# An attention and routed-layer kernel: turning q and k on TensorE and VectorE instead of by DMA transposes

## The chip, the cores and the metric

The kernel runs on one core of a Trainium2 chip. The metric is device time in microseconds (us) of one execution of the whole kernel. Its engines are TensorE (matmuls and transposes, PE in the profile), VectorE (DVE), ScalarE (ACT), GpSimd (POOL) and SyncE (SP, which issues the DMA transfers). Each works through its own instructions in a fixed order and waits on semaphores for the others.

## The reference, cut to what matters

Sixteen sequences of 512 tokens with 128 features go through an attention layer, a layer norm, a routed layer that works on 63 chosen tokens of each sequence, and a second layer norm. The change touches the first part: q and k.

```python
x = (16, 512, 128)
def _L0_attn_ref(x, w_q, w_k, w_v, w_o):          # 16 heads of 8 features
    q = rms_norm(split_heads(x @ w_q.T))
    k = rms_norm(split_heads(x @ w_k.T))
    v = split_heads(x @ w_v.T)
    scores = jnp.einsum('bhqd,bhkd->bhqk', q, k) / jnp.sqrt(jnp.float32(dk))
    scores = jnp.tanh(scores / SOFTCAP) * SOFTCAP
    probs = jax.nn.softmax(where(causal, scores, -inf), axis=-1)
    y = jnp.einsum('bhqk,bhkd->bhqd', probs, v)
    return y.transpose(0, 2, 1, 3).reshape(B, S, D) @ w_o.T
x = _layernorm(x + _L0_attn_ref(x, ...))
x = _layernorm(x + _L0_ffn_ref(x, ...))           # top-k routing, attention with RoPE, gelu layer
```

## The kernel before

A batch is one sequence; the tokens lie in four tiles of 128. Batches go in pairs p (eight pairs); k is 0 or 1 for the first or second of a pair. The kernel is a software pipeline: iteration p holds the attention scores of pair p and, beside them, earlier stages of the next batches and later stages of the pairs before. An iteration has 16 slots of two halves. In each half TensorE first computes the scores of half a group (two heads), and then the side work that a hand-written table names for that half: PE_ORDER for TensorE, VE_ORDER for VectorE, POOL_ORDER, ACT_ORDER. An entry such as `prep.qk0/1@0` is the step qk0 of the track prep, for batch k = 1 of pair p + 0. The middle iterations are one hardware loop (iterations()).

The track prep makes q, k and v of a batch. x is transposed (xT), q and k come out of ps_a in two halves (qk0, qk1, lines 1161 and 776), then v (line 1168). VectorE normalizes q and k (roots, qkn line 797) and writes their f16 high parts to the tile st (hi, line 803); GpSimd writes the f16 low parts (lo, line 577). st then holds tokens in partitions and 4 x 8 numbers for each head in a row. The scores need it turned: 32 numbers of a head in partitions, tokens in the row. That is what turn() does on SP: for q and k one DMA transpose each from st into q_st and k_st (line 491). Each signals the semaphore turned; TensorE waits for it ahead of a batch's first scores (line 1116), and GpSimd before it overwrites st with the squares of the next batch (sq).

The probabilities: ScalarE takes tanh (line 655) and exp (line 667), GpSimd masks (line 562), TensorE multiplies with v (pv, line 1130, four steps pv.0 to pv.3 a batch), and ScalarE may write the next probabilities into a buffer only when pv has read it.

The track fin does the output projection and the layer norm, route, sel, att and late are the routed layer: R (line 1220) gathers mask rows, hn (line 1017) is the normalized input of the gelu layer, its transpose is line 1297 and w1 line 1303. PSUM: ps_s takes scores, ps_y the results of pv, ps_a (one bank of 2 KB a partition) all of prep, ps_m (one bank) all else. BANK_READ lists for each use of ps_a or ps_m the VectorE step that has to have read the bank before; TensorE waits for it. So uses of one bank never overlap: write, copy, write.

On VectorE the step hi of the very first batch is followed by setup_routed(), the setup of angles and router weights (lines 697 to 724), which needs three small TensorE matmuls and a sine on ScalarE.

SP's own order in an iteration: load x_res and x_in of coming batches, turn(p, 1), a load, the stores of pair p - 3, turn(p + 1, 0).

Of the kernel before, what the change touches and what calls it, by code (L numbers as in the profile page):

```python
# [46 lines left out]
def moments_of(tiles, tag=""):  # L47
# [27 lines left out]
    "prep": ["xT", "qk0", "qk1", "v"],  # L75
# [23 lines left out]
    ["att.oT@-2", "att.wo@-2"], ["att.h2T@-2"],  # L99
    [], ["att.w1@-2", "pv.1/0@0"],  # L100
# [161 lines left out]
def build(nc, x, w_q, w_k, w_v, w_o, amask, pos, router_w, router_b, wq, wk, wv, wo, w1, w2, ln1, ln2, out):  # L262
    ctx = ExitStack()
    with ctx:
# [51 lines left out]
        q_st = sb("q_st", [P, 2, NT, 4, P], F16)  # L316
        k_st = sb("k_st", [P, 2, NT, 4, P], F16)
# [771 lines left out]
        def _(t_):  # L1089
# [281 lines left out]
```

## Time and profile before

| | us |
|---|---|
| median of 3 runs | 953.16 |
| lowest, highest | 952.56, 954.25 |
| the profiled execution | 953.16 |
| its span in the trace | 951.4 |
| TensorE, VectorE busy | 731.0, 678.2 |
| ScalarE, GpSimd busy | 609.6, 407.3 |
| one pair of the steady loop | 105.6 |

The span is from the first to the last instruction that the trace has; what lies around it is 1.8 us. The median is over whole executions.

### The profile page before, as it was taken

What the parts mean: (1) busy time and instruction counts of PE and PEld (TensorE: products, weight loads), DVE (VectorE), ACT (ScalarE), POOL (GpSimd) and SP (SyncE); (2) the same over time, 40 slices, a digit from 0 to 9 for tenths busy, and PEclk for the clock granted to TensorE, in tenths of its full rate; (3) what the DMA queues carried; (4) which work ended last, traced back from release to release, by engine and by line L of the source; (5) the groups of instructions that cost most, each with busy time, mean ns of one, the idle gap of its engine ahead of it and who ended that gap; (6) DMA issues with size and microseconds to landing.
All of it is one profiled execution on the core that took longest, in us unless ns stands there. A gap on an engine that the chain in (4) does not pass through costs nothing.

```text
span 951.4 us, 15701 instructions
## 1 busy us (share of the span) xinstructions
PE 731.0 (77%) x4976; PEld 398.3 (42%) x4976; DVE 678.2 (71%) x2013; ACT 609.6 (64%) x403; POOL 407.3 (43%) x776
## 2 busy tenths in 40 slices
PE   3388698889698869888788969887889869854652
PEld 2134253534364435345453436344454435344332
DVE  3633558856878897877787787877787885757454
ACT  0298899867785977697667848597667967700000
POOL 4163535653545554443554254444464353502100
PEclk9988777977797969796798769796789968765655
DMA  5320203050304030201202030202111030000001
GB/s 166 78 56 1 56 12 67 2 146 10 67 1 100 13 71 19 56 13 24 64 7 61 1 89 0 55 12 47 31 28 28 12 67 1 1 0 23 0 1 44
DMA packets 96898, 36.40 MB, mean 38 GB/s; under 512 B 68018, under 2 KB 94146, under 8 KB 96834
## 3 DMA queue, kind: packets, MB, share of 16 engines
q1 hardware_dynamic: 96834, 35.67, 16.2%
q8 instruction: 25, 0.41, 0.2%
q14 instruction: 39, 0.32, 0.1%
HBM read 14.69 MB, written 4.19 MB: 20 GB/s over the span
## 4 chain that ended last, share of the span: by engine, by line
PE 46%; DVE 29%; issue 13%; ACT 7%; POOL 2%; DVEq 1%; DMA 1%; POOLq 0%; SPq 0%; ACTq 0%
PE ps_y L1130 10%; PE ps_s L1116 9%; PE ps_m L1220 5%; ACT pr L667 4%; PE ps_m L1137 4%; DVE junk L887 3%; ACT th L655 2%; PE ps_a L1168 2%; PE ps_a L1161 2%; PE ps_m L1319 2%; PE ps_m L1187 2%; PE ps_m L1205 2%; PE ps_m L1266 2%; PE ps_m L1280 2%; PE ps_m L1303 1%
## 5 line engine op out<-in xcount | busy, mean ns | idle before, releaser
L655 ACT ACTIVATE th<-ps_s 128x1024 f32<-128x1024 f32 (+1 forms) x256 | 308.8, 1236 | 155.3 <-PE ps_s L1116 149.8
L667 ACT ACTIVATE pr<-th 128x2560 f32<-128x2560 f32 x128 | 298.8, 2335 | 31.0 <-PE ps_y L1130 31.0
L1116 PE MATMUL ps_s<-q_st,k_st 32*128 32x128 f16 (+3 forms) x1024 | 209.8, 342 | 26.2 <-ACT th L655 22.0
L562 POOL TENSOR_SCALAR_AFFINE_SELECT pr<-pr 128x256 f32<-128x256 f32 (+2 forms) x512 | 194.7, 413 | 0.0
L1130 PE MATMUL ps_y<-pr,v_aug 128*32 128x512 f32 (+3 forms) x2048 | 178.2, 496 | 3.8 <-POOL pr L562 3.8
L1116 PEld LDWEIGHTS ps_s<-q_st,k_st 32*128 32x128 f16 x1024 | 84.6, 102 | 125.0 <-issue 60.5
L577 POOL TENSOR_TENSOR st<-qk,st 128x1024 f16<-128x1024 f32 x32 | 73.1, 2303 | 103.7 <-DVE st L803 103.7
L1130 PEld LDWEIGHTS ps_y<-pr,v_aug 128*32 128x32 f32 x2048 | 65.3, 121 | 114.2 <-issue 96.2
L620 POOL TENSOR_TENSOR pool_mark<-head_of 128x1 f32<-128x1 f32 x128 | 26.5, 207 | 187.5 <-ACT pr L667 187.3
L565 POOL TENSOR_TENSOR st<-qk 128x1024 f32<-128x1024 f32 x16 | 30.3, 1893 | 48.9 <-DVE qk L776 48.9
L887 DVE TENSOR_SCALAR_CACHE_REDUCE junk<-w_wide,x 128x512 f32<-128x512 f32 x64 | 47.7, 746 | 2.0
L1220 PE MATMUL ps_m<-masks,E 128*64 128x512 f32 x128 | 43.0, 834 | 7.6 <-DVE vv L960 7.6
L1161 PE MATMUL ps_a<-wT,xT 128*128 128x256 f32 x128 | 41.8, 455 | 8.9 <-DVE qk L776 7.9
L565 POOL TENSOR_TENSOR r<-x,rw_row 128x512 f32<-128x512 f32 x16 | 18.9, 1178 | 58.6 <-DVE x L863 58.6
L1297 PE MATMUL ps_m<-ident,hn 128*128 128x128 f32 x8 | 3.8, 472 | 51.3 <-DVE hn L1017 51.3
L641 ACT ACTIVATE hq<-hu 128x512 f32<-128x512 f32 x8 | 5.0, 630 | 56.9 <-POOL hu L565 56.9
L813 DVE COPY y_u<-ps_y 128x512 f32<-128x512 f32 x32 | 21.9, 684 | 25.3 <-PE ps_y L1130 25.2
L565 POOL TENSOR_TENSOR k_wide<-qkT,head_of 128x1024 f32<-128x1024 f32 x16 | 30.1, 1904 | 19.0 <-DVE qkT L966 19.0
L894 DVE SCALAR_TENSOR_TENSOR junk<-w_wide,x,later 128x512 f32<-128x512 f32 (+1 forms) x64 | 36.0, 562 | 2.0
L637 ACT ACTIVATE pm<-pm 128x1008 f32<-128x1008 f32 x8 | 8.4, 1044 | 42.3 <-DVE pm L979 42.3
L776 DVE COPY qk<-ps_a 128x512 f32<-128x512 f32 x32 | 22.0, 686 | 18.1 <-PE ps_a L1161 18.1
L882 DVE COPY w_wide<-ps_m 128x512 f32<-128x512 f32 x16 | 11.1, 691 | 32.1 <-PE ps_m L1137 24.7
(182 smaller groups left out, 1198.5 us busy)
## 6 DMA issues: line engine op xcount, KB each, us to landing
masks<-in_L_ffn_attention_mask SPq DMA_DIRECT2D x5, 1024.0 KB, 5.6
x_in<-in_L_attn_x SPq DMA_DIRECT2D x16, 256.0 KB, 3.0
x_res<-in_L_attn_x SPq DMA_DIRECT2D x16, 256.0 KB, 3.1
result<-y_out SPq DMA_DIRECT2D x16, 256.0 KB, 2.3
w_sb<-in_L_ffn_w SPq DMA_DIRECT2D x2, 256.0 KB
q_st<-st SPq DMA_TRANSPOSE x16, 4.5
k_st<-st SPq DMA_TRANSPOSE x16, 4.8
pr<-in_L_attn_w_q SPq DMA_DIRECT2D x1, 64.0 KB, 1.9
```

Of the source, the lines that this page charges most:

```text
L562: return nc.gpsimd.affine_select(out=buf, in_=buf, compare_op=ALU.is_ge, fill=0.0, base=0, pattern=[[0, n], [1, P]] if n > 1 else [[1, P]] ...
L565: mul = lambda out, a, b: nc.gpsimd.tensor_tensor(out, a, b, ALU.mult)
L577: pl["prep"].done(nc.gpsimd.tensor_tensor(lo_parts[s], qk_twice[s], hi_parts[s], ALU.subtract), f"lo_{part}", b)
L655: nc.scalar.activation(th[:, gi % 2, c0:c1], ps_s[:, c0:c1], ACT.Tanh, scale=1.0 / (QK_SCALE ** 2 * DH ** 0.5 * SOFTCAP))\
L667: nc.scalar.activation(pr[:, gi % 4, :], th[:, gi % 2, :], ACT.Exp, scale=SOFTCAP)\
L887: step(lambda: nc.vector.tensor_scalar(junk[:, :], w_wide[:, :], x1[:, k, c, D:D + 1], 0.0, ALU.is_ge, ALU.add, accum_out=cnt_ge[:, c:c + ...
L894: step(lambda: nc.vector.scalar_tensor_tensor(junk[:, 0:n], w_wide[:, P * c:], x1[:, k, c, D:D + 1], later[:, 0:n], ALU.is_equal, ALU.mult ...
L1116: last = mm(ps_s[:, c:c + S - P * kb], k_st[32 * j:32 * j + 32, k, kb, g, :], q_st[32 * j:32 * j + 32, k, kb:NT, g, :], start=True, stop=True)
L1130: last = mm(ps_y[32 * j:32 * j + 32, P * kb:S], v_aug[:, k, kb, h, :], pr[:, gi % 4, c:c + S - P * kb], start=(q % 2 == 0 and kb == 0), st ...
L1137: last = tr(ps_m[:, P * c:P * c + P], src(c), ident[:, :])
L1161: last = mm(ps_a[:, 2 * D * (t % 2):2 * D * (t % 2) + 2 * D], xT[:, P * t:P * t + P], wT[:, 0:2, :].rearrange("p a d -> p (a d)"), start=T ...
L1220: last = mm(ps_m[SLOTS * k:SLOTS * k + SLOTS, :], E[:, c, SLOTS * k:SLOTS * k + SLOTS], masks[:, k, c, :], start=(c == 0), stop=(c == NT - 1))
```

## The change

The two DMA transposes of a batch are replaced by four steps st0 to st3, one for each tile of tokens. In a step TensorE transposes eight 128x128 f16 blocks of st (four groups of heads of q, four of k) into ps_a, read as f16, and VectorE copies the half with q to q_st and the half with k to k_st. q_st and k_st get the layout (4 groups, 512 tokens). The semaphore turned is gone: the first scores of a batch wait for the last copy kst3, GpSimd's sq waits for TensorE's st3 of the batch before. The new steps get places in the two tables, four for each batch of a pair, and the list of bank uses grows by them. On TensorE the setup matmuls move from behind v to ahead of the first st0. SP's program becomes a hardware loop, and it issues the stores of pair p - 2 at the end of iteration p instead of those of p - 3 in the middle.

```diff
 PE_ORDER:
-    ["att.oT@-2", "att.wo@-2"], ["att.h2T@-2"],
-    [], ["att.w1@-2", "pv.1/0@0"],
+    ["att.oT@-2", "att.wo@-2", "prep.st0/1@0"], ["att.h2T@-2", "prep.st1/1@0"],
+    ["prep.st2/1@0"], ["att.w1@-2", "prep.st3/1@0", "pv.1/0@0"],
...
-    [], ["sel.R@-1"],
-    ["pv.1/1@0", "sel.qkT@-1"], ["sel.RT@-1"],
-    ["fin.y0T/1@0"], ["sel.msel@-1", "att.S0@-1"],
+    [], ["prep.st0/0@1", "sel.R@-1", "prep.st1/0@1"],
+    ["pv.1/1@0", "sel.qkT@-1"], ["prep.st2/0@1", "sel.RT@-1"],
+    ["prep.st3/0@1", "fin.y0T/1@0"], ["sel.msel@-1", "att.S0@-1"],
 SP:
-            def turn(b, k):
-                if b.at_least(2):
-                    sp.wait_ge(scores_ready, (b - 1).no * 16)
-                for s, (dst, part) in enumerate(((q_st, "q"), (k_st, "k"))):
-                    pl["prep"].wait(sp, b, f"lo_{part}")
-                    sp.dma_start_transpose(out=dst[:, k].rearrange("p t g n -> p (t g) n"),
-                                           in_=st[:, s].rearrange("p t h c d -> p (t h c d)")).then_inc(turned[k], 16)
...
-                if live(p - 3, PAIRS):
-                    store(p - 3, 0)
-                    store(p - 3, 1)
-                if live(p + 1, PAIRS):
-                    turn(Batch(p, 2), 0)
...
+                if live(p - 2, PAIRS):
+                    store(p - 2, 0)
+                    store(p - 2, 1)
+            iterations(sp, body, 3, PAIRS - 3)
 GpSimd, prep_sq:
-                if b.at_least(1):
-                    pool.wait_ge(turned[1 - k], (b - 1).pair * 32 + 32)
+                pe["prep"].wait(pool, b - 1, f"st{NT - 1}")
 VectorE:
+            def prep_st(b, k, t):
+                pe["prep"].wait(v, b, f"st{t}")
+                if t == 0 and b.at_least(2):
+                    v.wait_ge(scores_ready, (b - 1).no * 16)
+                parts = ps_a[:, :].bitcast(F16).rearrange("p (s g q) -> p s g q", s=2, g=4)
+                ve["prep"].done(nc.vector.tensor_copy(q_st[:, k, :, P * t:P * t + P], parts[:, 0]), f"qst{t}", b)
+                ve["prep"].done(nc.vector.tensor_copy(k_st[:, k, :, P * t:P * t + P], parts[:, 1]), f"kst{t}", b)
 TensorE:
+            def prep_st(b, k, t):
+                if t == 0 and isinstance(b.no, int) and b.no == 0:
+                    setup_routed()
+                pl["prep"].wait(t_, b, "lo_k")
+                bank_free(f"prep.st{t}", b)
+                dst = ps_a[:, :].bitcast(F16)
+                for s in range(2):
+                    for g in range(4):
+                        c = (4 * s + g) * P
+                        last = tr(dst[:, c:c + P], st[:, s, t, 4 * g:4 * g + 4].rearrange("p h c d -> p (h c d)"),
+                                  ident16[:, :])
+                pe["prep"].done(last, f"st{t}", b)
...
-                            t_.wait_ge(turned[g[1]], g[0].pair * 32 + 32)
+                            ve["prep"].wait(t_, g[0], f"kst{NT - 1}")
```

VE_ORDER puts st0/1 behind the roots that are followed by hn, st1/1 and st2/1 ahead of the second layer norm's output (late.norm), st3/1 ahead of the copy of w1's result (att.h); st0/0 behind late.ln, st1/0 behind the next roots, st2/0 behind RT and st3/0 ahead of att.sc0.

TensorE in the loop, from the transpose of hn on (line 1297, in the changed kernel 1315), before:

```order
L1297 MATMUL ps_m<-ident,hn 128x128
L1116 MATMUL ps_s<-q_st,k_st 128x384
L1116 MATMUL ps_s<-q_st,k_st 128x128
L1116 MATMUL ps_s<-q_st,k_st 128x512
L1116 MATMUL ps_s<-q_st,k_st 128x256 x2
L1116 MATMUL ps_s<-q_st,k_st 128x384
L1116 MATMUL ps_s<-q_st,k_st 128x128
L1116 MATMUL ps_s<-q_st,k_st 128x512
L1303 MATMUL ps_m<-h2T,w_sb 128x128 x4
L1130 MATMUL ps_y<-pr,v_aug 32x512 x4
```

And in the changed kernel (line 1187 is a step of eight transposes of st, line 1123 the scores, 1321 is w1):

```order
L1315 MATMUL ps_m<-ident,hn 128x128
L1187 MATMUL ps_a<-ident,st 128x128 x8
L1123 MATMUL ps_s<-q_st,k_st 128x384
L1123 MATMUL ps_s<-q_st,k_st 128x128
L1123 MATMUL ps_s<-q_st,k_st 128x512
L1187 MATMUL ps_a<-ident,st 128x128 x8
L1123 MATMUL ps_s<-q_st,k_st 128x256 x2
L1123 MATMUL ps_s<-q_st,k_st 128x384
L1123 MATMUL ps_s<-q_st,k_st 128x128
L1123 MATMUL ps_s<-q_st,k_st 128x512
L1321 MATMUL ps_m<-h2T,w_sb 128x128 x4
L1187 MATMUL ps_a<-ident,st 128x128 x8
```

Three of the four steps of the pair's second batch now stand between hn's transpose and pv.1; the fourth (st0/1) stands ahead of the five scores before hn's transpose.

VectorE in the changed kernel, from the end of the roots to the first scores of the routed layer (lines 809 and 810 are the new copies; y_tm, x, w_wide and msel stand there as before):

```order
L809 COPY q_st<-ps_a 128x4x128
L810 COPY k_st<-ps_a 128x4x128
L869 TENSOR_SCALAR x<-r,mv,ln_v 128x128 x4
L972 COPY qkT<-ps_m 128x256
L819 COPY y_u<-ps_y 128x512
L945 COPY RT<-ps_m 128x512
L809 COPY q_st<-ps_a 128x4x128
L810 COPY k_st<-ps_a 128x4x128
L826 RECIPROCAL rd<-ps_m 128x32
L828 TENSOR_TENSOR y_tm<-ps_m,rd 128x4x64
```

Before, the same stretch had only the rows between the copies: x, qkT, y_u, RT, then the reciprocal. A third pair of copies (st3/0) stands ahead of the copy of sc.

## Rows read from the trace of the kernel before

**Rows 1.** Page, busy time of each engine: us, share of the span, instructions

```profile
PE 731.0 (77%) x4976; PEld 398.3 (42%) x4976; DVE 678.2 (71%) x2013; ACT 609.6 (64%) x403; POOL 407.3 (43%) x776
```

**Rows 2.** Page, chain that ended last, share of the span by engine

```profile
PE 46%; DVE 29%; issue 13%; ACT 7%; POOL 2%; DVEq 1%; DMA 1%; POOLq 0%; SPq 0%; ACTq 0%
```

**Rows 3.** Windows, one steady pair: stretch, length, PE, PEld, DVE, ACT, POOL busy; clock, DMA

```profile
459.80:565.40 105.60, 87.89 (x622) 47.91 (x622) 83.73 (x249) 75.78 (x50) 49.87 (x94) 0.81 0.16 35
```

**Rows 4.** Waits of TensorE: waiter, releaser, us in total, times, longest

```profile
PE ps_m L1297 <- DVE hn L1017: 51.3, 8, 7.7
...
PE ps_s L1116 <- DMA k_st<-st: 3.6, 1, 3.6
```

**Rows 5.** Windows of one pair, the three stretches with a low clock, columns as above

```profile
495.20:505.40 10.20, 8.12 (x27) 3.71 (x27) 9.67 (x42) 7.11 (x5) 6.72 (x11) 0.52 0.67 126
...
532.70:546.30 13.60, 13.14 (x54) 7.71 (x56) 8.94 (x22) 10.39 (x7) 3.48 (x6) 0.52 0.00 1
...
553.20:570.30 17.10, 9.46 (x40) 4.58 (x44) 15.95 (x54) 9.58 (x7) 12.34 (x24) 0.51 0.50 108
```

**Rows 6.** Timeline around hn: start, us, engine, line, operation, idle before and its releaser

```profile
552.32 4.59 POOL L577 TENSOR_TENSOR st<-qk,st 128x1024 f16<-128x1024 f32 x2 [13.40 <-DVE st L803]
...
553.72 1.46 PE L1116 MATMUL ps_s<-q_st,k_st 32*128 32x256 f16 x5
562.71 0.47 PE L1297 MATMUL ps_m<-ident,hn 128*128 128x128 f32 x1 [7.53 <-DVE hn L1017]
563.12 2.31 PE L1116 MATMUL ps_s<-q_st,k_st 32*128 32x384 f16 x8
565.36 2.08 PE L1303 MATMUL ps_m<-h2T,w_sb 128*128 128x128 f32 x8
567.36 3.98 PE L1130 MATMUL ps_y<-pr,v_aug 128*32 128x512 f32 x32
...
562.50 1.42 DVE L863 TENSOR_SCALAR x<-r,mv,ln_v 128x128 f32<-128x128 f32 x4
```

**Rows 7.** Timeline, the stores of a pair and the reading of x_res

```profile
460.40 1.41 SPq L496 DMA_DIRECT2D result<-y_out  x2
...
495.79 0.69 DVE L852 TENSOR_TENSOR r<-ps_m,x_res 128x512 f32<-128x512 f32 x1 [0.30 <-PE ps_m L1187]
```

**Rows 8.** Timeline of TensorE: four f32 transposes, five scores; transposes again, low clock

```profile
466.07 0.66 PE L1137 MATMUL ps_m<-ident,w_wide 128*128 128x128 f32 x4
466.65 0.82 PE L1116 MATMUL ps_s<-q_st,k_st 32*128 32x256 f16 x5
...
538.72 1.11 PE L1137 MATMUL ps_m<-ident,y_u 128*128 128x128 f32 x4
```

**Rows 9.** Lines by form, copies out of ps_a: count, busy us, mean ns, idle before

```profile
L776 DVE COPY qk<-ps_a 128x512 f32<-128x512 f32 x32 | 22.0, 686 | 18.1 <-PE ps_a L1161 18.1
...
L788 DVE COPY v_aug<-ps_a 128x256 f32<-128x256 f32 x32 | 12.0, 416 | 5.1 <-PE ps_a L1168 5.1
```

**Rows 10.** Timeline at the start, from the first split to the first scores

```profile
29.05 4.57 POOL L577 TENSOR_TENSOR st<-qk,st 128x1024 f16<-128x1024 f32 x2 [7.80 <-DVE st L803]
...
38.51 1.03 PE L1116 MATMUL ps_s<-q_st,k_st 32*128 32x384 f16 x3 [3.60 <-DMA k_st<-st]
...
39.66 0.20 DVE L724 COPY trig<-turn 128x64 f32<-128x64 f32 x1
```

**Rows 11.** Timeline around the mask gather R and RT

```profile
501.89 5.58 PE L1220 MATMUL ps_m<-masks,E 128*64 128x512 f32 x16 [1.04 <-DVE vv L960]
...
507.53 0.69 DVE L928 COPY w_wide<-ps_m 128x512 f32<-128x512 f32 x1 [2.07 <-PE ps_m L1220]
...
512.05 0.69 DVE L939 COPY RT<-ps_m 128x512 f32<-128x512 f32 x1 [0.32 <-PE ps_m L1137]
513.49 0.36 DVE L820 RECIPROCAL rd<-ps_m 128x32 f32<-128x32 f32 x1 [0.75 <-PE ps_m L1137]
...
517.40 0.69 DVE L972 SCALAR_TENSOR_TENSOR sc<-ps_m,msel 128x512 f32<-128x512 f32 x1 [1.18 <-PE ps_m L1266]
```

More of the change, by code:

```diff
@@ L74 @@
 PE_STEPS = {
-    "prep": ["xT", "qk0", "qk1", "v"],
+    "prep": ["xT", "qk0", "qk1", "v", "st0", "st1", "st2", "st3"],
     "fin": ["y0T", "y1T", "yT", "wo"],
@@ L119 @@
     ["prep.hi/1@0", "att.oT@-2", "prep.xT/0@1", "fin.ln/1@-1"],
-    ["att.x1f@-2", "att.ss@-2", "fin.root1/1@-1 & att.root1@-2", "fin.root2/1@-1 & att.root2@-2"],
-    ["att.hn@-2", "fin.x1/1@-1", "att.h2T@-2", "late.norm@-3"],
-    ["att.h@-2"],
+    ["att.x1f@-2", "att.ss@-2", "fin.root1/1@-1 & att.root1@-2", "fin.root2/1@-1 & att.root2@-2", "prep.st0/1@0"],
+    ["att.hn@-2", "fin.x1/1@-1", "att.h2T@-2", "prep.st1/1@0", "prep.st2/1@0", "late.norm@-3"],
+    ["prep.st3/1@0", "att.h@-2"],
     ["route.w/1@-1", "route.row/1@-1", "fin.yU0/0@0", "att.hp@-2", "route.ge/1@-1", "prep.qk0/0@1", "fin.y0/0@0",
@@ L130 @@
     ["fin.res/0@0", "fin.ln/0@0"], [],
-    ["sel.qkv@-1", "late.ln@-2"],
+    ["sel.qkv@-1", "late.ln@-2", "prep.st0/0@1"],
     ["fin.root1/0@0 & late.root1@-2", "sel.R@-1", "fin.root2/0@0 & late.root2@-2"],
-    ["fin.x1/0@0", "sel.qkT@-1"], ["fin.yU0/1@0", "sel.RT@-1", "fin.y0/1@0"],
-    ["route.w/0@0", "sel.msel@-1"], ["att.sc0@-1"],
+    ["prep.st1/0@1", "fin.x1/0@0", "sel.qkT@-1"], ["fin.yU0/1@0", "sel.RT@-1", "prep.st2/0@1", "fin.y0/1@0"],
+    ["route.w/0@0", "sel.msel@-1"], ["prep.st3/0@1", "att.sc0@-1"],
     [], ["att.mx0@-1", "prep.xT/1@1", "att.sc1@-1", "att.mx1@-1"],
@@ L179 @@
 BANK_READ = {
-    "prep.qk0/0": ["prep.xT/0@0"],
+    "prep.qk0/0": ["prep.xT/0@0", "prep.kst3/1@-1"],
     "prep.qk0/1": ["prep.xT/1@0"],
@@ L183 @@
     "prep.qk1/1": ["prep.qk0/1@0"],
+    "prep.st0/0": ["prep.vb/0@0"],
+    "prep.st0/1": ["prep.xT/0@1", "prep.vb/1@0"],
+    "prep.st1/0": ["prep.kst0/0@0"],
+    "prep.st1/1": ["prep.kst0/1@0"],
+    "prep.st2/0": ["prep.kst1/0@0"],
+    "prep.st2/1": ["prep.kst1/1@0"],
+    "prep.st3/0": ["prep.kst2/0@0"],
+    "prep.st3/1": ["prep.kst2/1@0"],
     "prep.v/0": ["prep.qk1/0@0"],
@@ L315, in build @@
                     for s in range(2)]
-        q_st = sb("q_st", [P, 2, NT, 4, P], F16)
-        k_st = sb("k_st", [P, 2, NT, 4, P], F16)
+        q_st = sb("q_st", [P, 2, 4, S], F16)
+        k_st = sb("k_st", [P, 2, 4, S], F16)
         v_aug = sb("v_aug", [P, 2, NT, H, 32])
@@ L403, in build @@
         gate_ready = sem("gate_ready")
-        turned = [sem(f"turned{i}") for i in range(2)]
         def tracks(engine, steps):
@@ L497, in store, with body @@
                   .then_inc(out_stored[k], 16)
-            for p in range(-1, PAIRS + 3):
+            def body(p):
                 if live(p, PAIRS):
                     load_res(Batch(p, 0), 0)
-                    if live(p + 1, PAIRS):
-                        load_x(Batch(p, 3), 1)
+                if live(p + 1, PAIRS) and live(p, PAIRS):
+                    load_x(Batch(p, 3), 1)
+                if live(p, PAIRS):
                     load_res(Batch(p, 1), 1)
-                    turn(Batch(p, 1), 1)
                 if live(p + 2, PAIRS):
                     load_x(Batch(p, 4), 0)
-                if live(p - 3, PAIRS):
-                    store(p - 3, 0)
-                    store(p - 3, 1)
-                if live(p + 1, PAIRS):
-                    turn(Batch(p, 2), 0)
-                if p in (1, 2):
+                if isinstance(p, int) and p in (1, 2):
                     pe["sel"].wait(sp, p - 1, "R")
@@ L1066, in _ @@
                      "prep.qkn": prep_qkn, "prep.hi": prep_split,
+                     **{f"prep.st{t}": (lambda b, k, t=t: prep_st(b, k, t)) for t in range(NT)},
                      "fin.yU0": lambda b, k: fin_yU(b, 0), "fin.yU1": lambda b, k: fin_yU(b, 1),
@@ L1115, in scores @@
                     c = COL[(hb_, kb)]
-                    last = mm(ps_s[:, c:c + S - P * kb], k_st[32 * j:32 * j + 32, k, kb, g, :],
-                              q_st[32 * j:32 * j + 32, k, kb:NT, g, :], start=True, stop=True)
+                    last = mm(ps_s[:, c:c + S - P * kb], k_st[32 * j:32 * j + 32, k, g, P * kb:P * kb + P],
+                              q_st[32 * j:32 * j + 32, k, g, P * kb:S], start=True, stop=True)
                 last.then_inc(scores_ready, 1)
@@ L1323, in _ @@
                      "prep.qk1": lambda b, k: prep_qk(b, k, 1), "prep.v": prep_v,
+                     **{f"prep.st{t}": (lambda b, k, t=t: prep_st(b, k, t)) for t in range(NT)},
                      **{f"pv.{q}": (lambda b, k, q=q: pv(b, k, q)) for q in range(4)},
```

5 lines of the change are left out of this document (2 added, 3 removed).

## The prediction

> **What bounds the kernel now.** I read the page's busy line first, then the engine shares of the chain that ended last, then one pair of batches of the steady loop split by the granted clock, then the waits, and last the two places where the change puts its work. TensorE is busy 77% of the span and VectorE 71%; no engine is full [rows 1]. The chain runs over TensorE for 46% and over VectorE for 29% of the span, and DMA holds 1% of it [rows 2]. So the bound is the exchange between these two: TensorE fills a PSUM bank, VectorE empties it, TensorE goes on. A pair takes 105.6 us, with 87.9 us of TensorE and 83.7 us of VectorE in it [rows 3]: 17.7 and 21.9 us are idle, and neither idle part can be filled freely, since each engine works through a fixed order. The longest wait of TensorE is the one for hn: 51.3 us in 8 waits [rows 4].
>
> The clock matters too. In three stretches of the pair, 10.2, 13.6 and 17.1 us long, the granted clock is 0.52, 0.52 and 0.51, that is 1.2 GHz; they hold 8.12 + 13.14 + 9.46 = 30.7 us of TensorE's work [rows 5]. Elsewhere it is 2.4 GHz.
>
> **What the change removes.** 32 DMA transposes on SP. TensorE waited for one once, 3.6 us [rows 4], at the first scores. In the loop their cost is hidden: scores of the second batch begin only after pv.1 of the first (which starts at 567.36), while GpSimd ends the split at 552.32 + 4.59 = 556.9 [rows 6]. So the most that goes away is 3.6 us, and what comes in its place at that point is priced below. The stores: SP now waits for one pair's normalization before it issues the next pair's loads. The two stores go out at 460.40, and the residual that is loaded behind them is read at 495.79 [rows 7]; 35 us are more than a load needs, I take nothing. If the cover went, it would be at most one load, some 3 us a pair.
>
> **What it adds.** Per batch four steps st0 to st3. Each is 8 transposes of 128x128 f16 on TensorE (512 in all) and two copies of 128x512 f16 out of ps_a on VectorE (128 in all).
>
> Price of 8 transposes. Lower bound, by columns: five f16 matmuls with 1536 columns take 0.82 us at the full clock and 1.46 us at the half clock [rows 6, 8]; 1024 columns are 2/3 of that, 0.55 and 0.97. Upper bound, four f32 transposes take 0.66 and 1.11 [rows 8], twice that is 1.32 and 2.22. The f16 rows use the same operand type and are nearer; with a little for the three more weight loads I take 0.65 and 1.1.
>
> Price of a copy. A copy of 512 f32 elements out of ps_a takes 686 ns, one of 256 takes 416 ns [rows 9]. 512 f16 elements are as many as the first and as many bytes as the second. I take the second, 0.42 us, so 0.8 us for a step's two copies; with the first it is 1.38. The Trainium skill, VectorE: DVE Perf Modes, section Why PSUM operands drop a tier, says that a PSUM operand still allows two packed 16-bit elements per cycle, and f32 only one. The two f32 rows agree with the second half; no run here yet shows the first. By that rule the lower price holds; against it the sum would be 27 us more (below).
>
> Totals: at these prices TensorE gets 64 x 0.08 to 0.14 = 5.2 to 8.8 us a pair and VectorE 16 x 0.42 = 6.7 us, into 17.7 and 21.9 us of idle time. What counts is where.
>
> **First batch.** GpSimd ends the split at 29.05 + 4.57 = 33.6; the scores started at 38.51 [rows 10]. Now the copies of st0 stand on VectorE behind the setup of the angles, which ends with the row at 39.66 + 0.20 = 39.9. Copies 0.8 give 40.7. Then three rounds follow in which nothing overlaps, since all use the one bank ps_a: 8 transposes on a slow clock 1.1, their way out 0.3, copies 0.8 = 2.2. So scores start at 40.7 + 6.6 = 47.3, **8.9 us** later. All that follows waits for them.
>
> **Second batch of a pair (st0/1 to st3/1), 8 times.** st0 comes on TensorE before the scores at 553.72 and waits there for GpSimd until 556.9; TensorE is idle until 562.71 anyway [rows 6], so transposes and scores (1.1 + 1.46) fit. But st0's two copies stand on VectorE directly ahead of hn: +0.8. Count from hn on (T). Before: hn's transpose 0.4, eight scores 2.3, w1 2.0, then pv.1 of the first batch 3.9: end at T + 8.6 (562.71 to 571.3) [rows 6]. After: hn's transpose 0.4, st1 1.1, three scores 0.9, end T + 2.4; st2 needs st1's copies, which VectorE starts behind x1 (1.42) and h2T once st1 is there, T + 1.7, and ends at T + 2.5. st2 1.1 gives 3.6, five scores 1.4 give 5.0, w1 2.0 gives 7.0, st3 1.1 gives 8.1. The clock came back about 7.6 us after TensorE took up work (562.71 to 570.3) [rows 5, 6]; if it does so again, pv.1 runs wholly at the full clock in 2.4 us, as later ones do, and ends at T + 10.5. That is 1.9 later. VectorE copies st3 ahead of hb (w1's result): 8.1 + 0.3 + 0.8 = 9.2, hb and the three steps to w_wide 2.3 more, 11.5; TensorE wants w_wide at 10.5 + 0.5 = 11.0, so 0.5 is rounded to 0.4. Sum 0.8 + 1.9 + 0.4 = **3.1 us**.
>
> **First batch of the next pair (st0/0 to st3/0), 7 times.** st0 stands ahead of the mask gather R at 501.89; TensorE waited there 1.04 [rows 11], which covers 1.1. Its copies fall into VectorE's wait of 2.07 for R [rows 11]. From then on the two engines alternate with gaps of 0.3 to 0.8 us, and each added piece counts: st1 (transposes 0.65 and copies 0.8 overlap other work of the other engine) 0.8; st2's transposes ahead of RT 0.65; st2's copies between RT's copy at 512.05 and the reciprocal at 513.49 0.8, because the transposes of y_u now stand behind st3, which waits for those copies; st3's transposes 0.65. st3's copies stand ahead of the scores' copy at 517.40, which had 1.18 of idle time in front [rows 11]: covered; if not, 0.8 more. Sum **2.9 us**.
>
> **The sum.** 8.9 + 8 x 3.1 + 7 x 2.9 = 54.0 us. The profiled execution took 953.16 us with a span of 951.4, and it is at the same time the median of the runs shown, so 953.2 + 54.0 = **1007.2 us**. A rough cross-check: some 6 us on each of two engines that wait for each other, about half of it in series, is 6 us a pair, as here.
>
> **Rivals.**
> Dearer pieces. Copies at 0.69 add 0.55 for each step on the path, three per batch: 15 x 1.65 + 4 x 0.55 = 27 us. Transposes at the f32 price add 3 x 1.1 for the second batch, 2 x 0.65 for the first, and 3.3 at the start: 26 + 9 + 3 = 38 us. So 1034 with the first, 1045 with the second, 1072 with both. For it speaks that each bound is a real row; against, that the f16 rows carry the same type. The order can be tighter than I see, which ends in the same region.
>
> The clock returns early. st0 gives TensorE work at 557 where it idled, and st1 to st3 fill the rest. If the clock is up from 562.7 on, the 6.9 us of half-clock work there (1.1 + 0.9 + 1.1 + 1.4 + 2.0 + 0.4) take half: 3.4 x 8 = 27 us less, 980 us. Against it speaks the middle stretch, where TensorE was busy 13.14 of 13.60 us and the clock was 0.52 all the same [rows 5]: being busy is not enough there. The Trainium skill, TensorE: Matmul & The Clock Gate, Part 4: PE-mode transpose, says that transposes do not count as busy time for the clock in the way matmuls do. That middle stretch agrees as far as it goes. By this rule the early return fails.
>
> Not slower. Two of the three slow stretches vanish, because the steps close the gaps ahead of them. All of them at the full clock would give back 30.7 / 2 = 15.4 us a pair; the change costs 6.0 plus 1.1 a pair for the start, so from 7.1 us, 46% of that, it turns into a gain; with both batches' stretches gone ((8.12 + 9.46) / 2 = 8.8 us) the time would be about 940. For it: the two lie where the added steps are, and there too the DMA engines are busiest, 0.67 and 0.50 [rows 5], which goes away. Against it: the 13.6 us stretch has a DMA share of 0.00 and is as slow, and at both places TensorE still waits for VectorE, which gets more to do.
>
> **How the numbers follow.** Forecast as summed (995 to 1020) 0.50; dearer pieces 0.20; clock early 0.18; not slower 0.12. The range leaves out the last and the upper part of the dear case: 968 to 1050. Faster by over 0.2% (about what a measurement of this kernel can tell from no change) 0.10, within it 0.02, slower 0.88.
>
> **What would show it.** In the profile after: 128 copies q_st and k_st from ps_a, mean 0.42 (right) or 0.69 us; the 8 transposes of a step 0.65 or 1.1 us; first scores at 47 us; a steady pair of 111 to 112 us; waits of TensorE's transposes into ps_a for VectorE's k_st copies; the wait for hn still some 7 us per pair. A pair below 106 us, or a mean granted clock well above the 0.81 of [rows 3] in it, would make the prediction wrong; so would a start that still begins at 38 us.

## The result and the profile after

| | before | after |
|---|---|---|
| median, us | 953.43 | 996.63 |
| lowest, highest | 952.56, 954.25 | 991.25, 1000.37 (4 runs) |
| span of the profiled execution | 951.4 | 992.9 |
| mean granted clock | 0.795 | 0.792 |

The medians of the table differ by **43.2 us**; the forecast was 54. Over seven runs of the changed kernel (three more: 998.32, 999.35 and 1002.62) the ratio is 1.0467 (95% interval 1.0421 to 1.0513), which is 40 to 49 us more. These runs scatter over 11 us, those of the kernel before over 2.

In the kernel after, line 1123 is the scores, 1137 pv, 1187 the new transposes, 809 and 810 the new copies, 1315 the transpose of hn, 1321 w1, 1238 the gather R. The page, busy time and chain by engine, answers [rows 1, 2]:

```profile
PE 777.2 (78%) x5488; PEld 443.0 (45%) x5488; DVE 710.4 (72%) x2141; ACT 610.8 (62%) x403; POOL 412.1 (42%) x776
...
PE 51%; DVE 31%; issue 12%; ACT 3%; POOL 1%; DVEq 1%; POOLq 0%; ACTq 0%
```

TensorE has 46 us more and VectorE 32 us more, and both hold more of the chain than before. The end comes 41.5 us later in the trace. DMA is gone from the chain, but it held 1% of it before.

The windows of one steady pair and of its stretches with a low clock (columns as in [rows 3, 5]):

```profile
600.80:709.90 109.10, 92.35 (x686) 52.87 (x686) 88.51 (x265) 75.86 (x50) 51.06 (x94) 0.81 0.05 15
...
637.10:647.30 10.20, 9.09 (x35) 4.48 (x35) 9.64 (x38) 7.04 (x5) 6.72 (x11) 0.52 0.00 1
...
674.60:681.40 6.80, 5.77 (x20) 4.03 (x21) 5.58 (x12) 3.46 (x3) 2.83 (x5) 0.53 0.00 0
...
684.90:688.30 3.40, 3.19 (x16) 2.08 (x17) 3.23 (x8) 3.37 (x3) 0.00 (x0) 0.55 0.00 0
...
695.20:712.20 17.00, 10.01 (x53) 6.66 (x54) 14.63 (x57) 9.79 (x7) 11.59 (x23) 0.51 0.04 13
```

A pair takes 109.1 us (the one before it 109.7) where it took 105.6, so 3.5 to 4.1 more. TensorE and VectorE are each busy 4.5 to 4.8 us more. The stretches of 10.2 and 17 us are where they were and as long, although the DMA share in them fell from 0.67 and 0.50 to 0.00 and 0.04. The middle one of 13.6 us became two of 6.8 and 3.4 us.

Waits of TensorE (waiter, releaser, us in total, times, longest), to be read against [rows 4]:

```profile
PE ps_m L1315 <- DVE hn L1023: 28.5, 8, 3.8
PE ps_a L1187 <- POOL st L574: 23.6, 8, 3.7
PE ps_a L1187 <- DVE k_st L810: 16.1, 12, 4.9
```

The long wait for hn (51.3 us) was cut in two: TensorE now first waits there for GpSimd's split, does st0 and five scores, and then waits for hn. In the six pairs where st0 stands ahead of hn, the timeline has 21.4 us of the 28.5 and 19.1 of the 23.6, together 40.5 us where the wait for hn was 44.2. So most of the idle time is still there, in two pieces. The wait for copies of k_st is new.

The price of the pieces, lines by form (count, busy us, mean ns, idle before):

```profile
L1187 PE MATMUL ps_a<-ident,st 128*128 128x128 f16 x512 | 57.4, 281 | 39.6 <-POOL st L574 23.6 <-DVE k_st L810 16.1
...
L809 DVE COPY q_st<-ps_a 128x512 f16<-128x512 f16 x64 | 26.9, 421 | 34.9 <-PE ps_a L1187 34.3
L810 DVE COPY k_st<-ps_a 128x512 f16<-128x512 f16 x64 | 26.4, 413 | 0.0
```

A copy costs 0.42 and 0.41 us, the lower of the two bounds. The 281 ns are the length of one transpose in a pipelined row; what eight of them hold TensorE is in the timelines (start, us, engine, line, operation, idle before and its releaser). First the start, against [rows 10]:

```profile
34.86 1.03 PE L1187 MATMUL ps_a<-ident,st 128*128 128x128 f16 x8
...
39.68 0.20 DVE L721 COPY trig<-turn 128x64 f32<-128x64 f32 x1
39.91 0.42 DVE L809 COPY q_st<-ps_a 128x512 f16<-128x512 f16 x1
40.25 0.41 DVE L810 COPY k_st<-ps_a 128x512 f16<-128x512 f16 x1
...
40.81 1.01 PE L1187 MATMUL ps_a<-ident,st 128*128 128x128 f16 x8 [4.91 <-DVE k_st L810]
...
46.57 1.03 PE L1123 MATMUL ps_s<-q_st,k_st 32*128 32x384 f16 x3 [0.85 <-DVE k_st L810]
```

The copies of st0 wait for the setup of the angles up to 39.9, then come three rounds of transposes and copies. The scores begin at 46.57 in place of 38.51. The two copies of a step start 0.34 us apart.

The same timeline around hn in the loop, against [rows 6]:

```profile
590.17 1.01 PE L1187 MATMUL ps_a<-ident,st 128*128 128x128 f16 x8 [3.10 <-POOL st L574]
591.11 1.46 PE L1123 MATMUL ps_s<-q_st,k_st 32*128 32x256 f16 x5
596.15 0.47 PE L1315 MATMUL ps_m<-ident,hn 128*128 128x128 f32 x1 [3.59 <-DVE hn L1023]
596.42 1.06 PE L1187 MATMUL ps_a<-ident,st 128*128 128x128 f16 x8
597.41 1.03 PE L1123 MATMUL ps_s<-q_st,k_st 32*128 32x384 f16 x3
598.37 1.03 PE L1187 MATMUL ps_a<-ident,st 128*128 128x128 f16 x8
599.34 1.46 PE L1123 MATMUL ps_s<-q_st,k_st 32*128 32x256 f16 x5
600.72 2.08 PE L1321 MATMUL ps_m<-h2T,w_sb 128*128 128x128 f32 x8
602.59 1.06 PE L1187 MATMUL ps_a<-ident,st 128*128 128x128 f16 x8
603.58 3.91 PE L1137 MATMUL ps_y<-pr,v_aug 128*32 128x512 f32 x32
...
705.27 0.47 PE L1315 MATMUL ps_m<-ident,hn 128*128 128x128 f32 x1 [3.61 <-DVE hn L1023]
...
712.67 2.36 PE L1137 MATMUL ps_y<-pr,v_aug 128*32 128x512 f32 x32
```

VectorE just ahead of that hn:

```profile
595.07 0.42 DVE L809 COPY q_st<-ps_a 128x512 f16<-128x512 f16 x1
595.41 0.41 DVE L810 COPY k_st<-ps_a 128x512 f16<-128x512 f16 x1
595.74 0.28 DVE L1023 TENSOR_SCALAR hn<-x1f,sel_v 128x128 f32<-128x128 f32 x1
```

From hn's transpose to w1 it was 2.65 us and is 4.57. In this pair pv.1 ran mostly at the half clock (3.91); in the next it ran at the full clock (2.36), as in five of the six pairs in which a pv.1 follows (2.36 to 2.63; before 2.83 to 3.98). From hn's transpose to the end of pv.1 that makes 9.8 to 10.1 us in five pairs and 11.3 in this one, against 7.5, 8.1 and then 8.5 to 8.6 four times.

And around R and RT, against [rows 11]:

```profile
649.28 0.62 PE L1187 MATMUL ps_a<-ident,st 128*128 128x128 f16 x8
...
654.88 0.69 DVE L945 COPY RT<-ps_m 128x512 f32<-128x512 f32 x1 [0.73 <-PE ps_m L1144]
655.49 0.41 DVE L809 COPY q_st<-ps_a 128x512 f16<-128x512 f16 x1
...
656.29 0.62 PE L1187 MATMUL ps_a<-ident,st 128*128 128x128 f16 x8 [0.91 <-DVE k_st L810]
656.75 0.61 PE L1144 MATMUL ps_m<-ident,y_u 128*128 128x128 f32 x4
657.39 0.36 DVE L826 RECIPROCAL rd<-ps_m 128x32 f32<-128x32 f32 x1 [1.16 <-PE ps_m L1144]
```

At the full clock eight transposes are a row of 0.62 us, and the next operation starts 0.46 us after them. From the start of R to the reciprocal it was 11.60 us and is 13.66 here. From R to sc, the copy of the routed layer's first scores, it was 15.5 and is 17.5: **+2.0**, not +2.9. Over the six pairs that have these steps beside a gather it is 2.0, 1.1, 1.2, 3.3, 2.0 and 3.1 more, 2.1 in the mean: the price differs from pair to pair. The gather R itself is 0.6 and 0.8 us shorter than before in the two cheap ones and 0.3 and 0.5 longer in the two dear ones.

### The profile page after: what moved, and what is told of

It reads as the page before. It is cut to its first block, busy times and chain, and to the rows that moved or that the text cites. A ratio compares the mean times of both kernels' runs of the same rounds, so it can differ in the third digit from the quotient of the medians.

```text
span 992.9 us, 17000 instructions
## 1 busy us (share of the span) xinstructions
PE 777.2 (78%) x5488; PEld 443.0 (45%) x5488; DVE 710.4 (72%) x2141; ACT 610.8 (62%) x403; POOL 412.1 (42%) x776
## 4 chain that ended last, share of the span: by engine, by line
PE 51%; DVE 31%; issue 12%; ACT 3%; POOL 1%; DVEq 1%; POOLq 0%; ACTq 0%
PE ps_s L1123 10%; PE ps_y L1137 9%; PE ps_m L1238 4%; PE ps_a L1187 4%; PE ps_m L1144 3%; DVE junk L893 3%; PE ps_m L1205 3%; PE ps_a L1175 2%; PE ps_a L1168 2%; PE ps_m L1298 2%; PE ps_m L1337 2%; PE ps_m L1284 2%; PE ps_m L1223 2%; ACT pr L664 2%; PE ps_m L1321 1%
## 5 line engine op out<-in xcount | busy, mean ns | idle before, releaser
L1123 PE MATMUL ps_s<-q_st,k_st 32*128 32x512 f16 (+3 forms) x1024 | 207.9, 338 | 10.1 <-ACT th L652 6.9
L560 POOL TENSOR_SCALAR_AFFINE_SELECT pr<-pr 128x256 f32<-128x256 f32 (+2 forms) x512 | 198.8, 421 | 0.0
L1137 PE MATMUL ps_y<-pr,v_aug 128*32 128x512 f32 (+3 forms) x2048 | 172.1, 482 | 3.4 <-POOL pr L560 3.4
L1187 PE MATMUL ps_a<-ident,st 128*128 128x128 f16 x512 | 57.4, 281 | 39.6 <-POOL st L574 23.6
L1187 PEld LDWEIGHTS ps_a<-ident,st 128*128 128x128 f16 x512 | 44.5, 127 | 62.3 <-issue 42.8
L809 DVE COPY q_st<-ps_a 128x512 f16<-128x512 f16 x64 | 26.9, 421 | 34.9 <-PE ps_a L1187 34.3
L634 ACT ACTIVATE pm<-pm 128x1008 f32<-128x1008 f32 x8 | 8.4, 1044 | 44.2 <-DVE pm L985 44.2
```

The source lines that it names most:

```text
L560: return nc.gpsimd.affine_select(out=buf, in_=buf, compare_op=ALU.is_ge, fill=0.0, base=0, pattern=[[0, n], [1, P]] if n > 1 else [[1, P]] ...
L1137: last = mm(ps_y[32 * j:32 * j + 32, P * kb:S], v_aug[:, k, kb, h, :], pr[:, gi % 4, c:c + S - P * kb], start=(q % 2 == 0 and kb == 0), st ...
L1187: last = tr(dst[:, c:c + P], st[:, s, t, 4 * g:4 * g + 4].rearrange("p h c d -> p (h c d)"), ident16[:, :])
```

## The experiments

The experiments keep some batches on the DMA transposes and turn the others on TensorE. Two numbers say how many pairs' first and second batches go by DMA; for those, the steps st0 to st3 are left out and SP works as before. Where the very first batch goes by DMA, the setup's matmuls also stand behind v again. All of them have the layout of q_st and k_st from before, which DMA writes.

**Run e1: all on TensorE, layout undone.**

```diff
-        q_st = sb("q_st", [P, 2, 4, S], F16)
+        q_st = sb("q_st", [P, 2, NT, 4, P], F16)
-  nc.vector.tensor_copy(q_st[:, k, :, P * t:P * t + P], parts[:, 0])
+  nc.vector.tensor_copy(q_st[:, k, t], parts[:, 0])
```

> The changed kernel with one thing undone: q_st and k_st keep the layout of the kernel before (4 tiles, 4 groups, 128), so a copy writes 512 elements in one row and the scores read q in steps as before. It is the base for the kernels that mix both ways. Theory A (what costs is the work of the steps on the two engines that wait for each other, the layout does nothing): 997 us, within 3 us, copies 0.42 us. Theory B (the strided layout costs something in the copies or in the scores): some 10 us less, copies well below 0.42.

Measured: 997.45 us (996.94 to 1005.38), 1.0481 (1.043 to 1.0533) times the 953.42 of before. No cost of the layout shows within these few us, and e1 is the base of what follows.

**Runs e2 and e3: each half alone.** e2 turns only the second batches of pairs on TensorE, e3 only the first ones.

```diff
+DMA_PAIRS = (8, 0)    # e2
+DMA_PAIRS = (0, 8)    # e3
+    def by_dma(self):
+        n = DMA_PAIRS[self.k]
+        return n == PAIRS or (isinstance(self.pair, int) and self.pair < n)
```

> Only the second batch of each pair (8 batches) is turned on TensorE and VectorE; the first batches, the very first among them, go by DMA transpose as before. By the trace of the changed kernel, from its markers, the second batches cost 14 us in sum: 967 us. By the terms of the prediction 8 x 3.1 = 25 us: 978. If each of the 16 batches cost the same, 43 / 2 = 22 us: 975. First scores at 38.5 us.

> The other half: only the first batch of each pair is turned on TensorE and VectorE, the second ones by DMA transpose. By the markers of the changed kernel 28 to 31 us, 8 of them at the start: 983 us. By the terms of the prediction 8.9 + 7 x 2.9 = 29 us: 982. If each batch cost the same, 975. First scores at 46.6 us. If the two halves add up, e2 and e3 together give the 43 us of the whole change; if the two sets of steps share a cause (both feed one queue), the sum of the halves is well above or below it.

Measured: e2 976.07 (974.37 to 976.49), ratio 1.0231 (1.0203 to 1.0259), **+22.7**; the term 8 x 3.1 says 24.8. e3 972.99 (968.99 to 980.18), ratio 1.022 (1.016 to 1.0279), **+19.6**; the terms 8.9 + 7 x 2.9 say 29.2. Together 42.3, so the halves add up to e1's 44.0. The interval of e3 is 15 to 27 us and does not reach 29.2, so the error is in e3's half. The forecasts made from single places of the trace after missed both times, on opposite sides: 14 us for 22.7 in e2, 28 to 31 for 19.6 in e3. The same price for each batch (975 us) lies near both; e4 tells it apart. Two low stretches of a pair in e3 (windows, as above):

```profile
549.60:556.40 6.80, 5.68 (x19) 3.98 (x19) 5.67 (x12) 3.56 (x3) 2.83 (x5) 0.52 0.00 0
...
559.90:563.30 3.40, 3.31 (x16) 2.08 (x17) 3.23 (x8) 3.37 (x3) 0.00 (x0) 0.53 0.00 0
```

With the first batches alone the 13.6 us stretch of [rows 5] shrinks as in the full change. In the two such pairs at 519 and 624 us R to sc is 1.7 and 1.9 longer, and from sc to the copy of oT, which stands behind that stretch, it is 1.9 and 1.8 shorter: there the net is near 0. In the one at 413 us R to sc is 3.3 longer for the same 1.9 back.

**Run e4: the first four batches by DMA.**

```diff
+DMA_PAIRS = (2, 2)
```

> The first four batches (pairs 0 and 1) go by DMA transpose, the other twelve on TensorE and VectorE. Theory A (the steps cost most where no wait hides them: the start, and the first two iterations, where the routed layer does not run yet and TensorE has no wait for hn): 21 of the 43 us go, 976 us. Theory B (each batch costs the same): 4/16 of 43 us go, 986 us. Theory C (the prediction's terms, only the start stands out): 8.9 + 2 x 3.1 + 2.9 = 18 of 54, a third, so 14 of 43 us: 982.

Measured: 976.05 (975.51 to 977.03), ratio 1.0227 (1.02 to 1.0255). 21.4 of e1's 44.0 us come from four batches of sixteen; the other twelve cost 22.6, 1.9 each. That is theory A.

**Runs e5 and e6: the pieces doubled.** e5 issues each transpose twice, e6 makes each copy once more into VectorE's scratch tile junk.

```diff
# e5
+                        for _ in range(2):
                             last = tr(dst[:, c:c + P], ...)
# e6
+                nc.vector.tensor_copy(junk[:, :].bitcast(F16)...[:, i], parts[:, i])
                 ve["prep"].done(nc.vector.tensor_copy(...parts[:, i]), ...)
```

> As e1, with each of the 512 transposes issued twice to the same place: 512 more transposes on TensorE, nothing more on VectorE. Price by the trace after: 8 transposes hold TensorE 0.94 us at the half clock and 0.5 us at the full clock. Theory A (the steps lie on the chain): start 3 x 0.94, second batches 3 x 0.94 x 8, first batches 4 steps of 0.5 to 0.94 x 7, together 35 to 46 us over e1. Theory B (TensorE's part is hidden by its idle time and the copies are what costs): under 15 us. Theory C (more TensorE work keeps the clock up): under 30 us, with a mean granted clock above 0.80 where e1 has 0.79.

> As e1, with each of the 128 copies made once more, into VectorE's own scratch row, ahead of the real one: 128 more copies on VectorE, 0.34 us apart, 44 us of VectorE time in sum, nothing more on TensorE. Theory A (the copies lie on the chain in the start, in three steps of a second batch and in two or three steps of a first batch): 2.7 + 8 x 2.0 + 7 x 1.4 to 2.0 = 29 to 33 us over e1. Theory B (TensorE's transposes are what costs): under 10 us.

Measured: e5 1025.33 (1021.77 to 1028.08), 28 over e1, at a mean granted clock of 0.796; e6 1031.99 (1030.3 to 1032.29), 34.5 over e1, at a clock of 0.764. In e5 TensorE's busy time grows by 35 us (779.0 to 814.3), and 28 reach the end; in e6 VectorE's grows by 43 (712.0 to 755.4), and 34.5 reach it. But in e6 the clock is part of the price: e1 ran at 0.791, and TensorE's busy time grows by 30 us for the same 5488 instructions. How much of the 34.5 is the copies' own length isn't set apart. The busy line of e6, and the wait behind the copies (16.1 us in the kernel after and in e1):

```profile
PE 809.1 (79%) x5488; PEld 448.8 (44%) x5488; DVE 755.4 (73%) x2269; ACT 612.5 (59%) x403; POOL 406.3 (39%) x776
...
PE ps_a L1214 <- DVE k_st L833: 29.8, 23, 5.6
```

e6 is near its theory A (29 to 33). e5 lies below its theory A (35 to 46) and above B (15). Its 28 us are inside theory C's bound of 30, but the clock, 0.793 to 0.800 in its runs, is not above 0.80 as C wanted. Both engines' parts cost time; neither is hidden.

**Run e7: the setup of the angles behind the last copies of batch 0.**

```diff
 def prep_split (VectorE), prep_st(t == 0) (TensorE):
-                if b.no == 0: setup_routed()
 def prep_st(t == 3), both engines:
+                if t == NT - 1 and b.no == 0: setup_routed()
```

> As e1, with the setup of the angles moved behind the last copies of the very first batch, on VectorE and on TensorE. Theory A (the first scores come late because the copies wait for that setup): first scores at 41.5 instead of 46.6 us. What of these 5 us reaches the end depends on the batch that is prepared next: its copies then wait for the 10 us of setup; between 0 and 5 us less than e1.

Measured: 996.96 (993.8 to 999.33), e1's time. In its trace the first scores start at 42.86, for 41.5 forecast. That is 3.7 us earlier than in e1, and the lead stays 3.6 up to about 460 us; at the end of the trace 0.2 are left. A lead at the start is not a lead at the end.

**Run e8: SP's order of before**, written out iteration by iteration, with the stores of p - 3 in the middle.

```diff
-                if live(p - 2, PAIRS): store(p - 2, 0); store(p - 2, 1)
-            iterations(sp, body, 3, PAIRS - 3)
+                if live(p - 3, PAIRS): store(p - 3, 0); store(p - 3, 1)
```

> As e1, with SP's order of the kernel before (no loop, stores of the pair before last in the middle of an iteration), and no DMA transposes. Theory A (SP's order does nothing): the same as e1 within 3 us. Theory B (loads queued behind a store that waits come late): up to 3 us a pair less than e1, 970 us.

Measured: 998.26 (992.53 to 1001.3), ratio 1.0483 (1.0449 to 1.0516). The order of the stores and loads does nothing that shows beside a scatter of some 8 us, and the 970 us of theory B are out. But its profiled execution was 8.2 us ahead of e1's from about 235 to 670 us, and 4.6 at the end, though TensorE and VectorE have the same work: the low-clock stretches fell elsewhere. Hence a lead or lag of a few us between two whole traces of this family carries no reading.

**Run e9: only the first batches of pairs 3 to 7** on TensorE.

```diff
+DMA_PAIRS = (3, 8)
```

> Only the first batches of pairs 3 to 7 (5 batches, in the steady loop) are turned on TensorE and VectorE, the other eleven by DMA transpose. Theory A (from the trace of e3: in the steady loop the steps cost 1.9 us from the mask gather to the scores of the routed layer, and the slow-clock stretch behind them then is shorter and gives 1.7 us back): 0 to 3 us over the kernel before, 953 to 957 us. Theory B (the prediction's term, 2.9 us each): 14.5 us, 968 us. Theory C (1.9 us each, nothing given back): 9.5 us, 963 us.

Measured: 967.69 (966.67 to 968.64), ratio 1.0148 (1.0128 to 1.0168): +14.8 for five batches, 3.0 each. My theory A, read from e3's trace, failed, and the prediction's term came out. In e3 all seven and the start together cost 19.6. In the trace R to sc is 1.5 to 1.8 longer each time; what follows it differs. Behind the first of the five, the transposes ahead of it, one window and the pv in it, in the kernel before (first fence) and in e9 (second):

```profile
332.61 0.63 PE L1137 MATMUL ps_m<-ident,y_tm 128*128 128x128 f32 x4 [0.47 <-DVE y_tm L822]
...
335.50:341.50 6.00, 6.00 (x64) 3.81 (x56) 5.63 (x15) 5.32 (x5) 0.00 (x0) 1.00 0.15 44
...
335.26 2.36 PE L1130 MATMUL ps_y<-pr,v_aug 128*32 128x512 f32 x32
```

```profile
334.16 0.63 PE L1175 MATMUL ps_m<-ident,y_tm 128*128 128x128 f32 x4 [0.47 <-DVE y_tm L859]
...
335.50:341.50 6.00, 6.00 (x33) 2.97 (x36) 5.62 (x15) 5.38 (x4) 0.00 (x0) 0.50 0.16 46
...
337.80 4.38 PE L1168 MATMUL ps_y<-pr,v_aug 128*32 128x512 f32 x32
```

The clock stayed at 1.00 there before and was 0.50 in e9. Ahead of it e9 is 1.55 us behind (334.16 for 332.61), at the end of the pv 4.6 (342.18 for 337.62): the half clock took 3.0. So the added steps cost 1.5 to 1.8 us directly, 8.2 for the five. From sc to the copy of oT, the stretch behind them, it is 2.5 longer in this pair, 1.9 shorter in the pair at 513 us, and 0.6 to 0.8 longer in the other three. That makes 11 of the 14.8; the rest is spread over the trace.

**Run e10: only batch 0 by DMA.**

```diff
+DMA_PAIRS = (1, 0)
```

> As e1, with the very first batch alone by DMA transpose. Theory A (what is lost at the start is lost to the end): first scores at 38.5, 8.1 us less than e1, 989 us. Theory B (as in e7, where 3.7 us at the start were gone at the end: the slow-clock stretches later take part of it back): 3 to 6 us less than e1, 992 us or more. With e4 (22 us less than e1 for the first four batches) it tells what batches 1 to 3 cost: 14 us by theory A.

Measured: 991.42 (989.53 to 997.4), ratio 1.0421 (1.0383 to 1.046), 6.0 less than e1, between the two theories' numbers. With e4: batches 1 to 3 cost 991.42 - 976.05 = 15.4, 5.1 each. Since both e1's and e10's runs scatter by some 8 us, the 6.0 are uncertain by as much again, and the 15.4, by the two intervals, by 4 to 5 (3.6 to 6.6 a batch). The traces lie on both sides: VectorE's first hn, of the first pair's routed layer, is at 183.54 before and at 205.29 in the kernel after, 21.8 us later, of which 8.1 are the start; in e8, with the same steps, it is at 198.33, 14.8 later.

**Runs e11 and e12: the clock alone.** The kernel before, with 12 (e11) or 20 (e12) f16 matmuls of 512 columns into ps_a ahead of the wait for hn. Their results aren't read; the output is unchanged.

```diff
 def att_h2T (TensorE):
+                ve["prep"].wait(t_, Batch(q + 3, 0), "xT")
+                for _ in range(12):      # e12: 20
+                    mm(ps_a[:, :], k_st[:, 0, 0, 0, :], q_st[:, 0, 0]..., start=True, stop=True)
```

> The kernel before (DMA transposes), with 12 f16 matmuls of 512 columns written to the free bank ps_a while TensorE waits for hn; their result is read by nobody. In that wait of some 7 us TensorE is idle, and afterwards the granted clock is at its low level for 7.6 us. Theory A (work in the wait brings the clock back earlier): 2 to 4 us less a pair, 925 to 940 us, granted clock above 0.82. Theory B (such work does not change when the clock returns, as the steps st0 and st1 did not in the changed kernel): 12 x 0.43 = 5.2 us fit into the wait, 953 us, within 2 us.

> As e11 with 20 matmuls. Theory A: 925 to 940 us. Theory B: 20 x 0.43 = 8.6 us at the low clock are up to 1.5 us more than the wait holds, so up to 12 us more than before, 965 us.

Measured: e11 953.57 (950.12 to 958.45), ratio 0.9989 (0.9969 to 1.0009); e12 954.91 (947.56 to 959.93), ratio 0.9988 (0.9958 to 1.0018), 10 runs each, against 954.34. The mean granted clock is 0.814 and 0.815 in place of 0.795. The timeline of e12 at hn, and the window that was at 0.51 in [rows 5]:

```profile
558.72 0.32 PE L1304 MATMUL ps_m<-ident,hn 128*128 128x128 f32 x1 [2.13 <-DVE hn L1017]
558.98 1.26 PE L1116 MATMUL ps_s<-q_st,k_st 32*128 32x384 f16 x8
...
553.20:570.30 17.10, 14.86 (x104) 7.59 (x106) 15.64 (x52) 10.32 (x8) 10.43 (x26) 0.89 0.43 95
```

The eight scores take 1.26 us, not 2.31, and hn to the end of pv.1 is 5.0 us in three pairs and 6.6 to 6.8 in three, where it was 7.5 to 8.6. At 694 us the trace is 7.9 us ahead; later it loses about 10. The clock can be brought back early at this place, and yet no gain can be measured in the whole. So each theory was half right: A on the clock, B on the time of e11. The 965 us of B for e12 did not come.

## Why the prediction was right, and where not

**What bounds the kernel**: right, as far as the waits show it. TensorE waited for a DMA transpose once, 3.6 us at the start; no run takes the transposes away alone. Neither the stores and loads in SP's new order (e8) nor the layout (e1) cost anything that shows.

**Prices.** The copy at 0.42 measured 0.42 and 0.41; the other bound, 0.69, and with it that rival fell. The rule of the Trainium skill, VectorE: DVE Perf Modes, section Why PSUM operands drop a tier, that packed 16-bit data can come from PSUM at up to two elements a cycle, f32 at one, agrees with the trace: 512 f16 elements take as long as 256 f32 ones (416 ns [rows 9]). Eight transposes were put at 0.65 and 1.1; the rows say 0.62 and 1.01 to 1.06, of which they hold TensorE 0.46 to 0.55 and 0.94 to 1.00.

**The start**: 8.9 forecast, 8.1 in the trace by the mechanism named. The difference is in the three rounds, at 1.96 us each ((46.57 - 40.7) / 3) for 2.2. In the whole time 6.0 show (e10), uncertain by as much.

**Second batches**: 24.8 forecast, 22.7 measured (e2). The working holds around hn. hn to w1 grew by 1.9. hn to the end of pv.1 was put at 10.5, which rested on the choice that pv.1 then runs at the full clock, and is 9.8 to 10.1 in five pairs; where the clock came later it is 11.3. Pair by pair that is 2.4, 2.0, 1.4, 2.7, 1.2 and 1.3 more than before, 1.8 in the mean for the 1.9 forecast. The copies ahead of hn make it 0.4 to 0.5 later, for 0.8: the two hold VectorE 0.67 us (595.07 to 595.74). The wait for w_wide (0.4) shows with 0.30 in the pair at 715 us and not in the pair at 603. Only six of the eight second batches have hn beside them; of the two others below.

**First batches of the next pair**: this is the step that failed. The term 7 x 2.9 was too large. e3 leaves 19.6 - 8.1 = 11.5 us for 20.3 forecast, or 13.6 if the start is worth e10's 6.0; by e3's interval it is 7 to 19 us, or 9 to 21 with the start at 6.0, so only the sum of the half (29.2) lies clearly outside. Two parts of it missed. The direct cost, R to sc, is 2.0 in the pair shown and 2.1 in the mean, not 2.9: from RT to the reciprocal 1.1 is added, where 0.8 for the copies and 0.65 for st3's transposes stood, since the latter hold TensorE 0.46 at the full clock; st1's 0.8 and st2's 0.65 together are 1.0. And I let nothing happen further on, while the stretch of 13.6 us at the half clock [rows 5] became 6.8 + 3.4 us; the 3.4 us less are worth 1.7, and from sc to the copy of oT it is 2.0 and 1.8 us shorter in the pairs at 534 and 644 us. In the pair at 216 us it is 4.4 shorter, in the three others between 0.5 shorter and 0.6 longer. Summed over the six pairs, 7.7 us come back, more than the 4.8 by which the direct cost was set too high. That is not a fixed gain: in e9 the same steps brought a slow stretch where there had been none, and the five batches cost 3.0 each (2.4 to 3.2 by the interval). The term was right there and wrong in the full change.

**One price for all pairs** hid a second miss, of the other sign. By the terms batches 1 to 3 cost 9.1 and the twelve others 36.0. The runs say 15.4 and 22.6. So the total is a little nearer than its parts. The twelve others were set 13.4 us too high, far outside e4's interval (19 to 24 us). The first four were set 3.4 too low (21.4 for 18.0), which is within the noise; of them batches 1 to 3 stand out. In the first two iterations no hn wait is there to cover st0. TensorE around batch 3 in the kernel after, and then the same scores in the kernel before:

```profile
163.48 0.60 PE L1123 MATMUL ps_s<-q_st,k_st 32*128 32x384 f16 x3 [0.36 <-ACT th L652]
167.81 1.04 PE L1187 MATMUL ps_a<-ident,st 128*128 128x128 f16 x8 [3.73 <-POOL st L574]
168.78 1.46 PE L1123 MATMUL ps_s<-q_st,k_st 32*128 32x256 f16 x5
172.53 1.01 PE L1187 MATMUL ps_a<-ident,st 128*128 128x128 f16 x8 [2.29 <-DVE k_st L810]
173.47 1.03 PE L1123 MATMUL ps_s<-q_st,k_st 32*128 32x384 f16 x3
```

```profile
152.54 1.03 PE L1116 MATMUL ps_s<-q_st,k_st 32*128 32x384 f16 x3 [2.52 <-ACT th L655]
```

3.73 us of waiting for GpSimd and 2.29 for the copies are both new. In part they take the place of waits for ScalarE (all waits of TensorE for th fell from 22.0 to 6.9 us). The clock is at the half behind the waits: three scores take 0.60 us ahead of them and 1.03 behind. That alone is not new: the same three scores took 1.03 before too, behind 2.52 us of waiting. The scores of batch 2, which ScalarE needs, now stand behind GpSimd's split and the copies. I had counted eight hn waits as covers; there are six.

**The signs named ahead.** The copies, the steps, the first scores (46.6 us) and the wait for k_st came as said, and the two waits beside hn are 3.6 + 3.1 us. The steady pair did not: 109.1 and 109.7 us for 111 to 112.

**The rivals.** Dearer pieces: fell with the prices. The clock early, from hn on: the rows around hn at 596 and 705 stand at the half clock up to w1, as the Trainium skill, TensorE: Matmul & The Clock Gate, Part 4: PE-mode transpose, would have it for transposes in this wait. e11 and e12 show that f16 matmuls in the same wait do bring it back, but they are more work than eight transposes, so they don't show that its being transposes is the reason. Nor does the middle stretch of [rows 5], from which I drew support: of its 13.14 us of TensorE work only three rows of four transposes, 3.3 us, are transposes. Not slower: two of the three stretches stayed as long as they were, and that rival fell with them; its reason, a quiet DMA, is also out, as their DMA share went to almost 0.

**Open** is what decides, from pair to pair and between two executions of one kernel, where a slow stretch falls. e9, e8 and the last part of e12 all lose or win 3 to 10 us by it; none of the runs here sets it apart. This is also why the 11.5 us of the first batches can't be split further.

## What to carry to other kernels

Where two engines hand one bank back and forth, transposes moved from DMA queues onto them cost time on both (here TensorE got 46 us more and VectorE 32, and 43 reached the end), and what they free is only the DMA wait that the trace shows. Price a step in each kind of iteration: the first two iterations lack the long wait that covers it in the loop, and cost some 5 us a batch against 1.9. Read a price in every pair of the trace and not in one (1.1 to 3.3 us here). Where stretches at the half clock lie between the edit and the end, a local sum is good to a few us a pair only, and a lead at one place of the trace (3.7 us in e7, 7.9 in e12) proves nothing for the whole.

## What was not expected

Twelve or twenty f16 matmuls in a wait raised the mean granted clock from 0.795 to 0.814 and 0.815; the twenty shortened the path at hn by up to 3.5 us, and the whole stayed the same within 0.4%. The profiled executions of e1 and e8, with the same work on TensorE and VectorE, differ by up to 8 us in mid-span, with the low stretches in other places. And a change that adds work at one place can take a slow stretch away at another (13.6 to 10.2 us) or bring one (e9).
